# Five fused 3x3 convolutions: VectorE's rounding split in two, read-outs reordered in the fill, the last task finished band by band

### What is the reference?

```python
# x: (32, 16, 256, 256) f32; all weights are 16 x 16 x 3 x 3
xq, wq = posit_round(x, 8, 1), posit_round(W0, 8, 1)     # sign * 2^e * (1 + f), few bits of f
x = conv3x3(xq, wq) + b0                                  # layer 0
x = conv3x3(relu(conv3x3(x, w1) + b1), w2) + b2 + x       # layers 1 and 2
x = conv3x3(relu(conv3x3(x, w3) + b3), w4) + b4 + x       # layers 3 and 4
rel  = tril(i - j)                                        # 256 x 256
nd   = log(|c * rel| + 1) / (log(|c * max(rel.max(-1), |L * L0|)| + 1) + 1e-6)
bias = relu(nd[..., None] * W1 + b1) @ W2 + b2            # 32 hidden values for each position
out  = x + bias.transpose(2, 0, 1)[None]
```

### What was edited?

VectorE's rounding of a unit is split into `step` (up to the sum) and `place` (the difference and the product with the sign), so that a read-out can stand between them; the two doubled rows of the ring are now copied instead of computed twice. In the fill the read-outs of VectorE and some units of ScalarE are put in another order, and layer 1's chunk 1 (`SHARED`) is read out by both engines. Layer 3 reads row 0 of the other band itself with short matmuls, as layer 1 did, and the GpSimd copy goes. In the last task the second part runs band 0 to its end before band 1, and VectorE waits for each band by itself.

```diff
-        read_out_band1 = {l: sem(f"read_out{l}_band1") for l in (0, 3)}
+        read_out_band1 = {l: sem(f"read_out{l}_band1") for l in (0, 1, 3)}
-        halo_done = {2: sem("halo_done2")}
+        last_band0_done = sem("last_band0_done")
...
+                last = l == 4 and i == CHUNKS - 1
+                def rounds(end):
+                    if end and last:
+                        return [(0, 0), (1, 0), (0, 1), (1, 1)]
+                    return [(0, 0), (0, 1), (1, 0), (1, 1)]
...
-                                    if l == 1 and seam:
+                                if l % 2 and seam:
...
+                        if end and last and (dx, band) == (1, 0):
+                            mm.then_inc(last_band0_done, 1)
...
-                    f0 = max(BANK * i, 0 if dr > 0 else (1 - dr) * PITCH if l == 1 else -dr * PITCH)
+                    f0 = max(BANK * i, 0 if dr > 0 else (1 - dr) * PITCH)
...
-                    if l == 3 and i == 0:
-                        pe.wait_ge(halo_done[2], 1)
...
-                slots = slice(0, 2 if l == 3 else SLOTS)
+                slots = slice(0, 2 if l == 3 or i == SHARED else SLOTS)
...  ScalarE's order
-            distance(7)
             sign(6)
             evacuate_shifted(1, 0)
             evacuate_aligned(1)
+            distance(7)
             lower(7)
...
             evacuate_shifted(3, 0)
             evacuate_aligned(3)
             take(11)
-            hidden(0)
             take(12)
+            magnitude(13)
             evacuate_shifted(1, 3)
-            take(13)
+            distance(12)
+            lower(13)
+            sign(13)
             evacuate_shifted(3, 1)
             evacuate_aligned(4)
+            hidden(0)
             take(14)
             take(15)
             hidden(1)
...  VectorE
-                last = dve.tensor_tensor(dst, a, c, ALU.mult)
-                if twice is not None:
-                    last = dve.tensor_tensor(twice, a, c, ALU.mult)
-                last.then_inc(q_ready, 1)
+                dve.tensor_tensor(dst, a, c, ALU.mult).then_inc(q_ready, 1)
...
+                rounded(u, q[:, :, at * PITCH:(at + r1 - r0) * PITCH])
+                if r1 > 1 and r1 % RING_Q == 1:
+                    dve.wait_ge(q_ready, u + 1)
+                    dve.tensor_copy(q[:, :, 0:2 * PITCH], q[:, :, at * PITCH:(at + 2) * PITCH])
...
                 for n in range(SLOTS):
+                    if c == CHUNKS - 1 and n == 0:
+                        dve.wait_ge(last_band0_done, 1)
+                    if c == CHUNKS - 1 and n == 2:
+                        dve.wait_ge(conv_done[4], CHUNKS)
...  VectorE's order
-            finish(6)
+            step(6)
             evacuate_first(1)
+            place(6)
             finish(7)
+            evacuate_band1(1, SHARED)
             clip(8)
             evacuate_first(2)
...
             clip(9)
+            residual(0)
             finish(8)
-            residual(0)
             finish(9)
             clip(10)
+            evacuate_band1(3, 0)
+            evacuate_first(3)
...
-            evacuate_first(3)
-            evacuate_band1(0)
             posit(10)
             residual(1)
             posit(11)
+            clip(13)
+            evacuate_band1(3, 1)
+            finish(12)
+            residual(2)
+            posit(13)
             dve.wait_ge(b_out_step, 2)
+            result(0)
-            for s in range(3, LAST):
+            for s in range(4, LAST):
                 posit(2 * s + 6)
...  GpSimd
-                if s == 2:
-                    halo(2)
```

More of the change, by code:

```diff
@@ L46 @@
 FILLING = 4
+SHARED = 1
 WARM = (5, 3, 2)
@@ L291, in wait_for_banks @@
                         pe.wait_ge(read_out_band1[m], j + 1)
+                    elif m == 1 and j == SHARED and band:
+                        pe.wait_ge(read_out_band1[1], 1)
                     elif SIGNALS[m] > 1:
@@ L320, in products @@
                 small_w = w[l][:, BIG:].rearrange("p (b d m) -> p b d m", b=BANDS, d=2)
+                last = l == 4 and i == CHUNKS - 1
[3 more added lines that the diff above has]
+                    return [(0, 0), (0, 1), (1, 0), (1, 1)]
                 def large(begin, end):
-                    for dx in range(2):
+                    for dx, band in rounds(end):
                         lo, n, cols = window(0, dx)
[L324 to L331, removed]
-                                    if l == 1 and seam:
[L333 to L338, removed]
@@ new lines, in large @@
+                        if begin and dx == 0 and band == 1:
+                            wait_for_banks(l, i, 1)
+                            if l == 1:
+                                pe.wait_ge(read_out_band1[0], min(i, CHUNKS - 1) + 1)
+                        for p in range(2):
+                            lanes = slice(HALF * p, HALF * (p + 1))
+                            for z in range(2):
+                                if l % 2 and seam:
+                                    pe.matmul(put[HALF * z:HALF * (z + 1), 2 * band + p, 0:PITCH], big_w[lanes, band, dx],
+                                              seam(src, lanes, 2 * (1 - band) + z, dx),
+                                              start=begin and dx == 0, stop=end and dx == 1, skip_group_check=True)
+                                mm = pe.matmul(put[HALF * z:HALF * (z + 1), 2 * band + p, lo:lo + n],
+                                               big_w[lanes, band, dx], cols(src, lanes, 2 * band + z),
+                                               start=begin and dx == 0, stop=end and dx == 1, skip_group_check=True)
@@ L353, in small @@
                         pe.wait_ge(seam_done, 1)
[L354 to L375, removed]
@@ new lines, in small @@
+                    for dx, band in rounds(end):
+                        if begin and dx == 0 and band == 1:
+                            wait_for_banks(l, i, 1)
+                            if l == 1:
+                                pe.wait_ge(read_out_band1[0], min(i, CHUNKS - 1) + 1)
+                        for p in range(2):
+                            for z in range(2):
+                                for quad in range(2):
+                                    odd = quad ^ flipped(l, band, False)
+                                    to = (1 - odd) ^ flipped(l, band, True)
+                                    lanes = slice(HALF * p + QUAD * quad, HALF * p + QUAD * (quad + 1))
+                                    at = HALF * z + QUAD * to
+                                    lo, n, cols = window(-1 if odd else 1, dx)
+                                    if l % 2 and seam and odd:
+                                        pe.matmul(put[at:at + QUAD, 2 * band + p, PITCH:2 * PITCH], small_w[lanes, band, dx],
+                                                  seam(src, lanes, 2 * (1 - band) + z, dx),
+                                                  start=begin and dx == 0, stop=end and dx == 1, skip_group_check=True)
+                                    mm = pe.matmul(put[at:at + QUAD, 2 * band + p, lo:lo + n],
+                                                   small_w[lanes, band, dx], cols(src, lanes, 2 * band + z),
+                                                   start=begin and dx == 0, stop=end and dx == 1,
+                                                   skip_group_check=True)
+                        if end and last and (dx, band) == (1, 0):
+                            mm.then_inc(last_band0_done, 1)
@@ L403, in seam @@
                     return src[lanes, slot, at:at + PITCH]
-                products(l, i, t[l - 1], window, seam if l == 1 and i == 0 else None)
+                products(l, i, t[l - 1], window, seam if i == 0 else None)
             def to_aligned(l, c, src, ring):
@@ L669, in clip, with step @@
                 dve.tensor_scalar(e, m.bitcast(U16), 0x7F80, None, ALU.bitwise_and).then_inc(exps_ready, 1)
-            def back(u, dst, twice):
+            def step(u):
+                if u > len(PARTS):
+                    return
                 n = unit(u)[1]
@@ L684, in back, with rounded @@
                 dve.tensor_tensor(m, m, g, ALU.add).then_inc(tot_ready, 1)
+            def rounded(u, dst):
+                n = unit(u)[1]
+                m, g = mag[:, u % MBUFS, 0:n], big[:, 0:n]
                 dve.wait_ge(tot_ready, u + 1)
@@ L691, in back, with place @@
                     a, c = a.rearrange("p (s m) -> p s m", s=SLOTS), c.rearrange("p (s m) -> p s m", s=SLOTS)
-                last = dve.tensor_tensor(dst, a, c, ALU.mult)
-                if twice is not None:
-                    last = dve.tensor_tensor(twice, a, c, ALU.mult)
-                last.then_inc(q_ready, 1)
-            def finish(u):
+                dve.tensor_tensor(dst, a, c, ALU.mult).then_inc(q_ready, 1)
+            def place(u):
                 if u > len(PARTS):
@@ L704, in finish @@
                     dve.wait_ge(conv_done[0], (r1 - RING_Q) // 4 + 1)
```

(38 more changed lines are left out.)

### What does the profiler show before the change?

One profiled execution on the slowest core, in us unless ns is written; L12 is line 12 of the kernel. 1 busy time (PEld: TensorE's weight loads), 2 busy tenths in 40 slices (PEclk: granted clock), 3 DMA queues, 4 the chain that ended last, 5 costly groups with the idle time before them and its releaser, 6 DMA issues.

```text
span 461.0 us, 17167 instructions; the slowest of 8 cores (457.8 to 461.0 us)
## 1 busy us (share of the span) xinstructions
PE 429.9 (93%) x7784; PEld 171.6 (37%) x7784; DVE 283.6 (62%) x502; ACT 304.1 (66%) x480; POOL 77.1 (17%) x152
## 2 busy tenths in 40 slices
PE   0787888989999999999999999999999999999994
PEld 0342322324434434334434434433433333343351
DVE  3899697886483857667583848666674415151524
ACT  6897869995676949495875859394957162524520
POOL 0002244001501032021201141102222040112010
PEclk9998999999999999999999999999999999999999
DMA  7833221004133150606041240503020201001204
GB/s 185 257 96 94 55 87 47 3 2 136 53 68 120 40 147 3 184 4 178 11 112 75 50 137 15 173 3 115 5 92 3 92 3 69 27 25 70 86 10 183
DMA packets 15480, 35.92 MB, mean 78 GB/s; under 512 B 2224, under 2 KB 2992, under 8 KB 15408
## 3 DMA queue, kind: packets, MB, share of 16 engines
q1 hardware_dynamic: 15408, 34.83, 24.9%
HBM read 18.05 MB, written 16.78 MB: 76 GB/s over the span
## 4 chain that ended last, share of the span: by engine, by line
PE 81%; DVE 7%; ACT 7%; DMA 2%; issue 1%; SPq 1%; POOL 0%; DVEq 0%; ACTq 0%
PE psum L336 48%; PE psum L372 30%; PE psum L311 4%; DMA x_in<-in_x 2%; ACT dist L514 1%; ACT t L547 1%; ACT mag L486 1%; ACT hid L567 1%; DVE mag L684 1%; DVE mag L686 1%; DVE q L692 1%; DVE big L679 1%; DVE mag L681 1%; ACT sgn L503 1%; ACT low L494 1%
## 5 line engine op out<-in xcount | busy, mean ns | idle before, releaser
L336 PE MATMUL psum<-t,w 64*64 64x512 f32 (+2 forms) x2112 | 232.4, 583 | 0.0
L372 PE MATMUL psum<-t,w 32*32 32x512 f32 (+2 forms) x4224 | 152.8, 590 | 10.7 <-ACT t L532 3.2
L547 ACT ACTIVATE t<-psum,b 128x2048 f32<-128x2048 f32 (+35 forms) x50 | 53.2, 1097 | 121.6 <-PE psum L336 64.4
L336 PEld LDWEIGHTS psum<-t,w 64*64 64x64 f32 x2112 | 77.6, 132 | 147.2 <-issue 144.2
L372 PEld LDWEIGHTS psum<-t,w 32*32 32x32 f32 x4224 | 69.5, 103 | 83.2 <-issue 58.3
L567 ACT ACTIVATE hid<-logs,ml,norm 128x64 f32<-128x64 f32 (+31 forms) x256 | 89.5, 457 | 5.7 <-PE psum L336 5.7
L830 POOL TENSOR_SCALAR t<-t,cst 128x4 f32<-128x4 f32 (+2 forms) x100 | 35.3, 380 | 307.3 <-ACT t L547 229.0
L749 DVE SCALAR_TENSOR_TENSOR o<-psum,b_out,t 128x256 f32<-128x256 f32 (+31 forms) x126 | 51.4, 480 | 39.5 <-PE psum L336 21.5
L717 DVE TENSOR_SCALAR t<-psum,b 128x1024 f32<-128x1024 f32 (+17 forms) x25 | 22.2, 913 | 61.5 <-PE psum L336 33.5
L733 DVE SCALAR_TENSOR_TENSOR t<-psum,b,t 128x512 f32<-128x512 f32 x64 | 43.5, 743 | 15.5 <-PE psum L372 14.6
L667 DVE TENSOR_SCALAR mag<-mag 128x1032 bf16<-128x1032 bf16 (+2 forms) x34 | 17.1, 503 | 38.6 <-ACT mag L486 38.6
(11 more groups left out here) (50 smaller groups left out, 184.5 us busy)
## 6 DMA issues: line engine op xcount, KB each, us to landing
out<-o SPq DMA_DIRECT2D x64, 256.0 KB, 3.4
x_in<-in_x SPq DMA_DIRECT2D x31, 516.0 KB, 6.1
w<-in_w SPq DMA_DIRECT2D x4, 192.0 KB, 8.3
x_in<-in_x SPq DMA_DIRECT2D x2, 258.0 KB, 4.1
raw<-in_w SPq DMA_DIRECT2D x1, 192.0 KB, 2.8
cst<-in_const SPq DMA_DIRECT2D x1, 130.5 KB, 5.6
scl<-in_scalars SPq DMA_DIRECT2D x1, 1.5 KB, 5.6
ml<-in_mlp SPq DMA_DIRECT2D x1, 1.5 KB, 5.6
```

Source lines behind the costliest of these rows:

```text
L336: mm = pe.matmul(put[HALF * z:HALF * (z + 1), 2 * band + p, lo:lo + n], big_w[lanes, band, dx], cols(src, lanes, 2 * band + z), start=begi ...
L372: mm = pe.matmul(put[at:at + QUAD, 2 * band + p, lo:lo + n], small_w[lanes, band, dx], cols(src, lanes, 2 * band + z), start=begin and dx ...
L547: a = act.activation(t[l][:, slots, PITCH + at:PITCH + at + m], banks(l, i)[:, slots, off:off + m], ACT.Relu, bias=b[:, l:l + 1])
```

### How fast was the old version?

| | us |
|---|---|
| median of 3 runs | 464.88 (464.77 to 465.59) |
| the profiled execution's own time | 463.06 |
| its span on the slowest core (core 7) | 461.0 |
| spans of the 8 cores | 457.8 to 461.0 |
| TensorE busy, of the span | 429.9 (93%) |
| ScalarE busy | 304.1 (66%) |
| VectorE busy | 283.6 (62%) |
| GpSimd busy | 77.1 (17%) |
| TensorE, VectorE and ScalarE busy from 20 to 112 us | 80.3, 76.4, 77.3 of 92 |
| granted clock of TensorE from 36 to 44 us | 0.79 |

### Did it help?

New time over old: 0.984, so faster.

The changed kernel took 457.41 us (median of 10 runs) against 464.82 us: a ratio of 0.984, with a 95% interval of 0.982 to 0.986, or 6.5 to 8.3 us less. The changed kernel's profiled execution took 457.5 us, with a span of 455.5 us on core 7, again the slowest; the other cores lie between 451.4 and 454.4. TensorE was busy 430.1 us, ScalarE 303.4, VectorE 284.9, GpSimd 77.0. That is within 1.3 us of before for each, so no engine has clearly less work: idle time went.

The account below looks back on a forecast made before the run. TensorE, almost always busy between 90 us and the tail, was the bound; only its idle time could go. The fill's 7.3 us less about 2 left 5.3, plus 1.6 at the end: 6.9, or 458.0 us, 8 in 10 between 455.8 and 461.5.

Parts of the forecast that it names:

- the first stop: TensorE's first idle time in the fill, 3.18 us, ending with ScalarE's read-out; to shrink to 1.9 us, saving 1.2.
- The clock: In the fill, 64 small matmuls after the first stop took 3.83 us, not 2.33, through the clock; 1.5 us saved.
- the new stop: In the fill, TensorE at layer 4's first chunk, with hidden(0) behind three read-outs; costs about 2 us.
- The second stop: TensorE's second idle time in the fill, 1.49 us; sharing the read-out of layer 1's chunk 1 saves 0.4.
- The third stop: TensorE's third idle time in the fill, 1.39 us, for the halo copy; all 1.4 saved, less 0.2 for short matmuls.
- The fourth and fifth: TensorE's last two idle times in the fill, 1.75 and 1.33 us; reading layer 3's band 1 earlier saves 1.7 + 1.3.
- The tail: VectorE's 2.98 us of reads after the last matmul; four of six fall under the matmuls, 1.6 us less.
- The way to end slower: In the fill, ScalarE and VectorE can't take the denser order, hidden(0) slips another 9 us: 467 us; chance of slower 0.04.

### Why was the prediction right in the sum, and where it missed?

The forecast was 458.0 us, within 455.8 to 461.5; measured were 457.41. The main cause of the 7.4 us is that TensorE stands still less while the pipeline fills, because VectorE and ScalarE read PSUM out ahead of work that nobody waits for. On cores whose clock stayed up, TensorE reached layer 4's first bias matmul 4.8 us sooner: 1.3 by the first stop, and 3.5 from there (58.76 us instead of 62.2). The second cause is the last task done band by band, 1.58 us on six of the eight cores and nothing on the other two. Together they make 6.4 on a core that has both, beside 6.5 to 8.3 measured; the rest is not assigned to a mechanism.

The two profiled executions lie only 5.6 us apart (463.06 and 457.5), in part since core 7, the slowest in both, lost 1.2 us of its gain behind the fill. From layer 4's first bias matmul to the last 32 matmuls it took 347.7 us before and 348.9 after, where an undisturbed core took 347.2 in both kernels. Its granted clock was 0.81 in two stretches of 4 to 5 us after the change, at 110 and at 163 us, as was core 6's. No run ties that to the change.

**The first stop, 1.2 us: right.** It was to shrink from 3.18 to 1.9 us by moving the distance, a step of ScalarE's rounding, behind its read-out, with VectorE ready in time because its own rounding is split around its read-out. It is 1.85. With the rounding put back in one piece the stop stayed at 1.85, but the 64 matmuls behind it took 3.42 us instead of 2.34, and the kernel took 459.26 us. So the distance moved behind the read-out is worth the 1.3 us of the stop, and the split 1.0 us more behind it.

**The clock, 1.5 us: missed.** The forecast was that a stop of 1.9 us would leave the clock up. In the profiled runs the clock fell behind the first stop on 5 of 8 cores before (stop 3.18) and still on 3 of 8 after (stop 1.85), with core 7, the slowest, in both: the same 64 matmuls took 3.83 us both times. On two more cores it fell behind the new stop of 2.0, where 32 matmuls took 5.36 us instead of 3.67, so that on five of eight cores it fell somewhere in the fill, as many as before. Over the profiles of six kernels with the stop of 1.85 us and nothing held up behind it, the clock fell there on 15 of 48 cores. The Trainium skill, in "TensorE: Matmul & The Clock Gate", section "What's actually happening", says that the clock gate watches activity in a free-running way that does not restart with the kernel, so that the point of the transition varies. That cores with the same stop of 1.85 us differ fits this, and does not prove it. After the shorter stop the fall was rarer and not ruled out, and the slowest of eight cores sets the time.

**The second stop, 0.4: right.** It went from 1.49 to 1.10 us. The forecast put it down to the read-out of layer 1's chunk 1, shared by two engines now; no run separates that from the rest.

**The third stop, 1.4 less 0.2 for the short matmuls: the gain right, the price mis-sized.** It ended with GpSimd's copy of layer 2's first rows. That copy was replaced by short matmuls, and residual(0), VectorE's read-out that it waits for, moved ahead of two roundings; both were to remove the stop. It is gone. But 32 more, short matmuls cost 0.9, not 0.2: layer 2's task and layer 3's first one behind it take 8.96 us together (57.83 to 66.79 on core 7), and took 8.09 before, without the stop between them (59.66 to 69.14, less 1.39):

```profile
59.66 2.35 PE L372 MATMUL psum<-t,w 32*32 32x512 f32 x64
...
69.14 1.05 PE L336 MATMUL psum<-q,wq 64*64 64x512 bf16 x16
```

With GpSimd's copy back and all else as changed there was still no stop at this place, the fill was 0.96 us shorter on an undisturbed core, and the kernel took 455.93 us. Only with residual(0) put back behind a rounding as well did the stop return, at 1.53 us, and the kernel took 457.15. The new order alone does what the prediction partly credited to the removal of the copy.

**The fourth and fifth, 1.7 + 1.3: too small.** Reading layer 3's band 1 out ahead of other work was to save them. The forecast took the idle times in the trace's brackets as the whole cost. Both stops cut a task of 64 small matmuls into 16 and 48, which took 1.09 + 2.21 us, against 2.36 and 2.40 in one piece: another 0.9 each. With VectorE's two read-outs put back behind the normalisation, the fourth stop returned with 1.87 us idle and the undisturbed fill grew by 2.8; the kernel took 461.67 us. So these two were worth 2.7 and 2.2; the fifth was not put back by itself, and its 2.2 is read from the traces alone.

**The new stop of 2 us for hidden(0), ScalarE's hidden values of the bias: right.** ScalarE has them to do behind three read-outs now. The stop is 2.00 us, and cuts a task as well, which costs 0.2 more (3.67 + 3.66 against 7.10). Without chunk 0's hidden values and its bias matmuls the stop vanished, and the kernel took 454.71 us. Smaller stops of 0.48 and 0.34 us, for VectorE and GpSimd, then came up behind it.

**The tail, 1.6: right where the reads set the end.** With band 0 finished early, VectorE reads it while the last matmuls run: 1.58 us in the trace of the slowest core. On two of the eight cores the last reads waited 0.4 and 0.46 us for an earlier store, and the end came no sooner after the last matmuls (9.7 and 9.8 us) than before (9.5 to 10.0). With the last task as before the kernel took 458.42 us, and VectorE's reads ended 6.71 us after the last matmuls began, as before the change, instead of 5.14.

The sum, then, came out by misses that cancel: of the 6.9 us forecast, 1.5 for the clock that the slowest core did not get back, 0.7 for the short matmuls and 0.2 at the new stop have to go, and 1.9 for the two cut tasks come on top: 6.4. The way to end slower, with ScalarE and VectorE unable to take the denser order, did not occur: they were busy 78.6 and 80.9 us of 92, and only the stop that was forecast came of it.

### What carries over to other kernels?

Where engines follow a hand-written order, put the read-out that the next task waits for ahead of work that is needed later, and cut a long chain of small operations so that it fits between. Price a stop by what the task would take in one piece, not by its bracket: here a wait that cut 64 small matmuls cost 0.9 us more than its idle time, and one that came inside a group did not show as idle time at all. Where a cut task is of 64x64 matmuls the extra was 0.2 to 0.3 us. When a producer is reordered, ask first whether a copy is still late before it is replaced: here, with the producer moved, it was not, and the replacement cost 0.9 us.

### What was unexpected of the hardware?

Behind the same stop of 1.85 to 2.0 us the granted clock halved on one core, at a loss of 1.4 to 1.7 us, and stayed up on the next. The windows of the changed kernel, core 4 and then core 0, around the new stop (busy time and count of TensorE, its weight loads, VectorE, ScalarE, GpSimd, then granted clock, DMA share and GB/s):

```profile
94.00:98.00 4.00, 4.00 (x28) 1.62 (x27) 3.88 (x6) 4.00 (x5) 2.18 (x1) 0.65 0.02 4
```

```profile
90.00:96.00 6.00, 3.99 (x40) 1.33 (x32) 5.18 (x6) 6.00 (x12) 1.91 (x1) 1.00 0.01 3
```

Between full speed and the lower of the two levels, 1.2 GHz, which the granted clock shows as 0.5 (core 7 from 40 to 42 us), 0.65 is a mix of both within 4 us.

A third value came up behind the fill. Core 7 of the changed kernel, with TensorE busy throughout:

```profile
110.00:114.00 4.00, 4.00 (x82) 1.30 (x73) 1.00 (x2) 0.29 (x1) 2.88 (x6) 0.81 0.76 274
163.00:166.00 3.00, 3.00 (x96) 1.32 (x94) 0.33 (x1) 0.33 (x1) 1.18 (x2) 0.81 0.20 75
```

Core 6 had it at the same times, and no other core. It cost core 7 most of the 1.7 us by which its way from the first bias matmul to the tail is longer than an undisturbed core's. What brings it about is open.

VectorE's clip took 2.16 us instead of 0.42 in the changed kernel when it met GpSimd's copy of ring rows (VectorE, then GpSimd, core 7):

```profile
96.00 2.16 DVE L680 TENSOR_SCALAR mag<-mag 128x1032 bf16<-128x1032 bf16 x1
98.19 0.43 DVE L682 TENSOR_SCALAR exps<-mag 128x1032 uint16<-128x1032 uint16 x1
```

```profile
95.97 1.90 POOL L890 COPY t<-t 128x2064 f32<-128x2064 f32 x1 [6.93 <-DVE t L757]
```

The copy starts 0.03 us ahead of the clip and is over at 97.87, and the clip ends 0.3 us after it, at 98.16: for most of its 2.16 us it was held up. The Trainium skill, in "SBUF — State Buffer", section "SBUF: two separate sides", says that VectorE, in a 2-port performance mode or with two SBUF inputs, and GpSimd share one pair of ports as an exclusive lock: whichever starts first has it for the whole instruction. These rows agree, if the clip, with its one input, runs in such a mode, which no row here tells. It cost no time here, since TensorE did not wait for that rounding.
